# A one-core token mixer with attention and expert feed-forward: input loads on two buffers and spread over the samples, a new step order, and a reworked threshold search at the hand-over

## What was changed

The input sample has two buffers, and its load waits for the projections of the sample two back. At the start the load of the projection weights has a semaphore of its own, and the value weights are scaled later. The loads for the later stages are issued in six parts behind the AUG transfers of samples 1 to 4. The step orders and PSUM banks are new. For the last sample, M_PV and M_ROW begin with their first part, and the logits move to the selection's buffer through two queues ahead of the row store. The epsilon of the layernorm is added by VectorE instead of GpSimd. In the selection the current threshold is no longer kept in a column of its own but derived from the candidates; the sum of the probabilities moves into the search; and the two place arrays are summed by TensorE in PSUM as they are transposed.

```diff
@@ -58,37 +58,36 @@
 ORDER_TEXT = {
     "pe": """
-P1.1@2 P1.7@2 DEN@1 V@2 DEN_T@1 OT.0@1 OT.1@1 NM@2 M_TR.1 M_TR.3 M_TR.2 M_TR.0 A_K@3 P2.0@2
-P2.2@2 M_PV M_XNT@1 P2.1@2 P2.6@2 A_Q@3 M_HIDK.0@1 M_HIDK.1@1 M_HIDE.0@1 M_HIDE.1@1 M_KQ@1
-P2.3@2 P2.4@2 M_ROW M_E.1@1 M_E.0@1 M_LG P2.5@2 P1.6@3 M_LGT M_S1.0@1 P2.7@2 P1.0@3 M_S1.1@1
-P1.2@3 P1.5@3 PV.0@2 P1.3@3 P1.4@3 PV.1@2
+M_S1.1@-1 P1.2@1 P1.5@1 PV.0 P1.3@1 P1.4@1 PV.1 P1.1@1 P1.7@1 V@1 DEN OT.0 OT.1 DEN_T NM@1
+M_TR.1@-1 M_TR.3@-1 M_TR.2@-1 M_TR.0@-1 A_K@2 P2.2@1 P2.0@1 M_PV@-1 M_XNT A_Q@2 P2.3@1 P2.1@1
+M_HIDK.0 M_HIDK.1 P2.4@1 M_HIDE.0 M_HIDE.1 M_KQ P2.6@1 M_ROW@-1 M_E.0 M_E.1 P2.5@1 P1.6@2
+M_LG@-1 M_S1.0 P2.7@1 M_LGT@-1 P1.0@2
 """,
     "act": """
-M_EXP.0 PV_CP.1@1 DEN_CP@1 V_CP.1@2 V_CP.0@2 NM_CP@2 M_TR_CP.1 M_TR_CP.3 M_TR_CP.2 M_TR_CP.0
-PART1.3@3 PART1.2@3 EXP.0@2 EXP.2@2 PART2.3@3 PART2.2@3 M_XNT_CP@1 EXP.6@2 PART1.0@3 PART1.1@3
-M_HIDK_R.0@1 M_HIDK_R.1@1 EXP.1@2 PART2.0@3 M_HIDE_R.1@1 M_HIDE_R.0@1 PART2.1@3 EXP.3@2 M_ROW_CP
-EXP.4@2 M_LG_CP EXP.5@2 EXP.7@2 M_EXP.2@1 M_EXP.1@1 M_EXP.3@1 PV_CP.0@2
+M_EXP.3@-1 PV_CP.0 M_EXP.1@-1 M_EXP.0@-1 PV_CP.1 V_CP.1@1 DEN_CP V_CP.0@1 NM_CP@1 M_TR_CP.1@-1
+M_TR_CP.3@-1 M_TR_CP.2@-1 M_TR_CP.0@-1 PART1.2@2 PART1.3@2 EXP.2@1 PART2.2@2 EXP.0@1 PART2.3@2
+M_XNT_CP PART1.0@2 EXP.1@1 PART1.1@2 M_HIDK_R.0 M_HIDK_R.1 PART2.0@2 EXP.3@1 M_HIDE_R.1
+M_HIDE_R.0 EXP.4@1 EXP.6@1 M_ROW_CP@-1 PART2.1@2 EXP.5@1 M_LG_CP@-1 EXP.7@1 M_EXP.2
 """,
     "dve": """
-MAX.6@2 M_LGT_CP@-1 M_MAX.2 MAX.0@2 M_MAX.1 MAX.2@2 MAX.5@2 M_MAX.3 MAX.3@2 MAX.4@2 M_MAX.0
-MAX.1@2 MAX.7@2 SPLIT@2 RDEN@1 NORM.0@1 NORM.1@1 ADD.0@1 ADD.1@1 M_STAT@1 REST.3@3 REST.2@3
-M_XN@1 M_H2 M_STAT2 REST.0@3 REST.1@3 M_XN2 M_KT@1 M_QT@1 M_E_B.1@1 M_E_B.0@1
+M_MAX.3@-1 MAX.2@1 MAX.5@1 M_MAX.1@-1 M_MAX.0@-1 MAX.4@1 MAX.3@1 MAX.1@1 MAX.7@1 SPLIT@1 RDEN
+NORM.0 NORM.1 ADD.0 ADD.1 M_STAT REST.2@2 REST.3@2 M_XN M_H2@-1 M_STAT2@-1 REST.0@2 REST.1@2
+M_XN2@-1 M_KT M_QT M_E_B.0 M_E_B.1 MAX.6@2 M_MAX.2 M_LGT_CP@-1 MAX.0@2
 """,
     "pool": """
-SUM.0@2 STACK.3@3 M_RSTD2 STACK.2@3 STACK.0@3 STACK.1@3 SUM.2@2 SUM.1@2 SUM.3@2 M_HRES@1
-M_RSTD@2
+SUM.2 STACK.1@1 SUM.1 SUM.3 M_RSTD STACK.2@2 SUM.0@1 M_RSTD2@-1 STACK.3@2 M_HRES STACK.0@2
 """,
     "sp": """
-STORE_H@-2 STORE_ROW@-2 LOAD_X@3 AUG@2
+LOAD_X@3 STORE_H@-2 STORE_ROW@-2 AUG@2
 """,
 }
 BANK_TEXT = """
-A_K=3,2 A_Q=2,1 DEN=0 DEN_T=3 M_E.0=1 M_E.1=2 M_HIDE.0=2 M_HIDE.1=3 M_HIDK.0=3 M_HIDK.1=0 M_KQ=0
-M_LG=3 M_LGT=3 M_PV=0 M_ROW=3 M_S1.0=1,2 M_S1.1=3,0 M_TR.0=1 M_TR.1=3 M_TR.2=0 M_TR.3=2 M_XNT=3
+A_K=3,2 A_Q=2,1 DEN=3 DEN_T=3 M_E.0=2 M_E.1=0 M_HIDE.0=2 M_HIDE.1=1 M_HIDK.0=3 M_HIDK.1=0 M_KQ=3
+M_LG=3 M_LGT=3 M_PV=0 M_ROW=1 M_S1.0=1,2 M_S1.1=3,0 M_TR.0=1 M_TR.1=3 M_TR.2=0 M_TR.3=2 M_XNT=3
 NM=2 OT.0=0 OT.1=1 P1.0=5 P1.1=5 P1.2=4 P1.3=4 P1.4=5 P1.5=5 P1.6=5 P1.7=4 P2.0=5 P2.1=4 P2.2=4
-P2.3=4 P2.4=5 P2.5=4 P2.6=5 P2.7=4 PV.0=2 PV.1=3 V=2,1
+P2.3=5 P2.4=4 P2.5=4 P2.6=5 P2.7=4 PV.0=2 PV.1=0 V=2,1
...
-    c["search"] = np.tile(np.concatenate(
-        [(np.arange(1, 4) - 0.5 * SEARCH_UNIT[i] / SEARCH_STEP[i]) * SEARCH_STEP[i]
-         for i in range(len(SEARCH_STEP))] + [PASS_AT]).astype(np.float32)[None, :], (P, 1))
+    at = [np.arange(1, 4) * SEARCH_STEP[i] - 0.5 * SEARCH_UNIT[i]
+          for i in range(len(SEARCH_STEP))]
+    moves = [at[i] - at[i - 1] if i % (HIGH_BITS // 2) else at[i]
+             for i in range(HIGH_BITS // 2)]
+    moves += [at[HIGH_BITS // 2]] + [at[i] - at[i - 1] for i in range(HIGH_BITS // 2 + 1, len(at))]
+    c["search"] = np.tile(np.concatenate(moves + [PASS_AT]).astype(np.float32)[None, :], (P, 1))
...
+        xT = sb("xT", [P, 2, L])
         part1 = sb("part1", [P, 4, L], BF16)
         rest = sb("rest", [P, 4, L])
...
@@ -433,6 +440,10 @@
             for i in range(LOOP_END, B - OFF_MIN):
                 turn(i)
+        LATER = (1, 1, 1, 2, 3, 4)
+        for t in LATER:
+            assert not LOOP_FIRST <= t - off_of["AUG", 0] < LOOP_END
+
         w_in_s = [sem(f"w_in{s}") for s in range(2)]
...
+            load(stack_in, ((w_stack[:, :, :], A["w_stack"].rearrange("j p n -> p j n")),))
             def load_rest():
+                load(coef_in, ((coef[:, :], A["coef"]),))
                 load(const_in, (
-                    (coef[:, :], A["coef"]), (w_v[:, :], A["w_v"]),
+                    (ident[:, :], A["ident"]), (w_v[:, :], A["w_v"]),
                     (mixw[0:C, 0:1],
                      A["alpha"].rearrange("(a n) -> a n", a=1).to_broadcast([C, 1])),
                     (mixw[C:P, 0:1],
@@ -482,27 +492,36 @@
             def load_x(t, k):
-                if exists(t):
-                    sp.wait_ge(one_full, linear(full_count, per_turn["ONE"], "A_K", 0, t, 1))
-                    sp.sem_inc(sp_waits, 1)
-                    sp.wait_ge(one_full, linear(full_count, per_turn["ONE"], "V", 0, t, 1))
-                    sp.sem_inc(sp_waits, 1)
-                sp.dma_start(xT[:, :], A["x"][bass.ds(t, 1), :, :].rearrange("a n l -> (a n) l"))\
-                    .then_inc(x_in, 16)
+                if exists(t, 2):
+                    for name in ("A_Q", "A_K", "V"):
+                        sp.wait_ge(one_full, linear(full_count, per_turn["ONE"], name, 0, t, 2))
+                        sp.sem_inc(sp_waits, 1)
+                sp.dma_start(xT[:, buf(t), :], A["x"][bass.ds(t, 1), :, :].rearrange("a n l -> (a n) l"))\
+                    .then_inc(x_in[buf(t)], 16)
                 if isinstance(t, int) and t == 0:
                     load_rest()
-            def load_later_parts():
-
-                for dst, n in ((group, "group"), (before, "before"), (expert, "expert"),
-                               (search, "search"), (tok_col, "tok_col"),
-                               (tok_row, "tok_row")):
+            def load_selection(parts):
+
+                for dst, n in parts:
                     with nc.allow_non_contiguous_dma(reason="one column, once"):
                         sp.dma_start(dst[:, :], A[n]).then_inc(sel_in, 16)
-                sp.dma_start(iota[:, :, :].rearrange("p n c -> p (n c)").bitcast(I32),
-                             A["iota"].to_broadcast([P, HI * NC * B // 2])).then_inc(sel_in, 16)
+
+            def load_later_parts(t):
+
+                if t == LATER[0]:
+                    load_selection(((group, "group"), (before, "before")))
+                if t == LATER[1]:
+                    load_selection(((expert, "expert"), (search, "search")))
+                if t == LATER[2]:
+                    load_selection(((tok_col, "tok_col"), (tok_row, "tok_row")))
+                if t == LATER[3]:
+                    sp.dma_start(iota[:, :, :].rearrange("p n c -> p (n c)").bitcast(I32),
+                                 A["iota"].to_broadcast([P, HI * NC * B // 2]))\
+                        .then_inc(sel_in, 16)
                 for e in range(2):
-                    load_expert(sp, e, e)
+                    if t == LATER[4 + e]:
+                        load_expert(sp, e, e)
             def aug(t, k):
@@ -511,8 +530,8 @@
                 sp.dma_start(q_st[MAX_ROW:MAX_ROW + 6, buf(t), :, :]
                              .rearrange("r p (c q) -> r (p c) q", q=P),
                              nm_T[:, :]).then_inc(aug_in, 16)
-                if isinstance(t, int) and t == B - 1:
-                    load_later_parts()
+                if isinstance(t, int):
+                    load_later_parts(t)
...
@@ -521,25 +540,28 @@
                 sp.dma_start(dst, h2[:, :, :]).then_inc(h2_out, 16)
             def store_row(m, k):
-                if isinstance(m, int) and m == B - 1:
+                final = isinstance(m, int) and m == B - 1
+                if final:
                     sp.wait_ge(lgT_out, 16 * (B - 1))
                     for j in range(NC):
                         sp.dma_start(lgs[0:(B - 1) * E, j * P:(j + 1) * P],
                                      lg_d[0:B - 1, j, 0:E, :]).then_inc(sel_in, 16)
+                    sp.wait_ge(lgT_ok, after("M_LG_CP", m))
+                    sp.sem_inc(sp_waits, 1)
+                    for j in range(SP_LGS):
+                        sp.dma_start(lgs[m * E:(m + 1) * E, j * P:(j + 1) * P],
+                                     lgT[j * ROWS:j * ROWS + E, :]).then_inc(sel_in, 16)
                 sp.wait_ge(xn2_ok, after("M_XN2", m) * NC)
                 sp.sem_inc(sp_waits, 1)
                 sp.wait_ge(rowlg_ok, after("M_LGT_CP", m))
                 sp.sem_inc(sp_waits, 1)
                 dst = tab_d[bass.ds(m * L, L), :].rearrange("(c p) n -> p c n", p=P)
                 sp.dma_start(dst, row[:, :, :]).then_inc(row_out, 16)
+                if final:
+                    return
                 sp.wait_ge(lgT_ok, after("M_LG_CP", m))
                 sp.sem_inc(sp_waits, 1)
-                if isinstance(m, int) and m == B - 1:
-                    for j in range(NC):
-                        sp.dma_start(lgs[m * E:(m + 1) * E, j * P:(j + 1) * P],
```

(168 more changed lines are left out.)

## The computation

```python
h = tok(x, w1..w12, alpha, gamma)                    # 16 samples of 512 x 128
h = h + attn(layernorm(h), We1, be1, We2, be2, Wk1, bk1, Wk2, bk2)
h = h + ffn(layernorm(h), Wr, W1, b1, W2, b2)
...
# tok: four softmax attentions per sample over 512 tokens, head width 8, value width 64
scores = jnp.einsum('bld,bmd->blm', q, k) / scale
return jnp.einsum('blm,bmd->bld', jax.nn.softmax(scores, axis=-1), v)
...
# attn: two-layer projections (128 -> 256 -> 128), then one softmax attention, 512 x 512 per sample
embs = jax.nn.relu(x @ We1 + be1) @ We2 + be2
kq = jax.nn.relu(x @ Wk1 + bk1) @ Wk2 + bk2
...
# ffn: each of 8 experts picks the 1024 tokens (of 8192) with the largest probability
probs = jax.nn.softmax(x_flat @ Wr, axis=0)
vals, idx = jax.lax.top_k(probs.T, 1024)
h = jax.nn.gelu(jnp.einsum('ecd,edf->ecf', x_flat[idx], W1) + b1[:, None, :], approximate=False)
out_e = jnp.einsum('ecf,efd->ecd', h, W2) + b2[:, None, :]
output = jnp.zeros_like(x_flat).at[idx.reshape(-1)].add((vals[..., None] * out_e).reshape(-1, 128))
```

## Where the time went without the edit

| | before |
|---|---|
| device time, median of 3 | 900.31 us (898.57 to 901.92) |
| profiled execution, its own time | 901.42 us |
| span of its profile | 899.6 us |
| mean granted TensorE clock | 0.932 of full speed |
| busy: TensorE | 779.9 us (87%) |
| busy: VectorE / ScalarE / GpSimd | 554.0 / 478.3 / 514.0 us |
| moved by DMA | 30.67 MB, mean 34 GB/s |

### Its profile

How to read it: one execution, slowest core, us unless ns; L and a number is a source line. 1 busy time by engine, 2 the same in 40 slices (tenths; PEclk the granted TensorE clock), 3 DMA queues, 4 the chain that set the end, 5 groups by cost and what they waited for, 6 DMA issues and landing times.

```text
span 899.6 us, 14708 instructions
## 1 busy us (share of the span) xinstructions
PE 779.9 (87%) x4538; PEld 455.8 (51%) x4538; DVE 554.0 (62%) x1290; ACT 478.3 (53%) x787; POOL 514.0 (57%) x377
## 2 busy tenths in 40 slices
PE   3589999999999999999999996874779999998741
PEld 0223654654644544544545543542558877775531
DVE  3366888788788788788788783454885551322100
ACT  3526866866857857757758753431312543253330
POOL 2348458458458458468468462500005687888885
PEclk9999999999999999999999998995985887899766
DMA  2000010110110110110100105011001324445332
GB/s 51 12 13 1 13 41 1 41 40 1 41 40 2 39 39 0 39 30 9 39 27 12 41 7 152 17 31 33 0 1 33 65 43 69 69 68 98 39 39 27
DMA packets 48416, 30.67 MB, mean 34 GB/s; under 512 B 10349, under 2 KB 43885, under 8 KB 48237
## 3 DMA queue, kind: packets, MB, share of 16 engines
q1 hardware_dynamic: 37100, 21.37, 8.6%
q0 software_dynamic: 11264, 8.66, 7.2%
HBM read 15.98 MB, written 13.83 MB: 33 GB/s over the span
## 4 chain that ended last, share of the span: by engine, by line
PE 57%; POOL 15%; issue 11%; DVE 10%; DMA 2%; ACT 2%; SPq 2%; POOLq 0%; DVEq 0%; ACTq 0%
PE mmisc L1085 13%; POOL out L1583 9%; PE tmisc L1150 6%; PE mmisc L1104 5%; POOL g_sb L1575 5%; PE mmisc L937 4%; DVE nmax L773 3%; PE scores L1043 3%; PE tmisc L1116 3%; PE mmisc L1014 3%; PE tmisc L937 3%; PE scores L1060 3%; DVE flags L1389 2%; PE scores L1306 2%; PE mmisc L1031 2%
## 5 line engine op out<-in xcount | busy, mean ns | idle before, releaser
L773 DVE TENSOR_REDUCE nmax<-scores 128x2 f32<-128x1024 f32 x128 | 151.7, 1219 | 51.2 <-PE scores L1043 51.2
L592 POOL TENSOR_TENSOR p_sum<-p_sum,pT 128x1024 f32<-128x1024 f32 x64 | 149.9, 2353 | 5.7 <-POOL p_sum L592 5.7
L685 ACT ACTIVATE pT<-scores 128x1024 f32<-128x1024 f32 x128 | 129.5, 1030 | 14.0 <-PE scores L1060 13.3
L1085 PE MATMUL mmisc<-pT,v_sb 128*64 128x512 f32 x512 | 119.3, 609 | 1.0 <-issue 1.0
L1583 POOL DMA_INDIRECT out<-y,idx x64 | 104.0, 1625 | 24.7 <-issue 22.1
L1575 POOL DMA_INDIRECT g_sb<-table_scratch,idx x64 | 64.0, 1001 | 83.4 <-issue 82.7
L583 POOL TENSOR_TENSOR p_sum<-pT 128x1024 f32<-128x1024 f32 x32 | 75.6, 2364 | 50.9 <-ACT pT L685 50.8
L600 POOL TENSOR_SCALAR rstd<-var 128x4 f32<-128x4 f32 x32 | 6.2, 193 | 170.3 <-DVE var L830 170.3
L1631 ACT ACTIVATE hT<-scores,b 128x512 f32<-128x512 f32 x64 | 43.3, 687 | 100.6 <-PE scores L1707 100.6
L1717 PE MATMUL tmisc<-w,hT 128*128 128x128 f32 x512 | 65.5, 289 | 14.2 <-ACT hT L1631 14.2
L1717 PEld LDWEIGHTS tmisc<-w,hT 128*128 128x128 f32 x512 | 62.5, 203 | 18.9 <-ACT hT L1631 18.9
(11 more groups left out here) (185 smaller groups left out, 1581.6 us busy)
## 6 DMA issues: line engine op xcount, KB each, us to landing
table_scratch<-row SPq DMA_DIRECT2D x16, 272.0 KB, 2.6
xT<-in_x SPq DMA_DIRECT2D x16, 256.0 KB, 2.6
out<-h SPq DMA_DIRECT2D x16, 256.0 KB, 2.4
w<-in_w SPq DMA_DIRECT2D x16, 256.0 KB
iota_sb<-in_iota SPq DMA_DIRECT2D x1, 1024.0 KB
g_sb<-table_scratch,idx POOLq DMA_INDIRECT x64, 2.5
out<-y,idx POOLq DMA_INDIRECT x64, 3.3
logits_scratch<-lgT SPq DMA_DIRECT2D x15, 64.0 KB, 2.1
```

The lines of the kernel that those rows point to most:

```text
L592: nc.gpsimd.tensor_tensor(p_sum[:, 2 * p:2 * p + 2, :], p_sum[:, 2 * p:2 * p + 2, :], pT[:, kc, 2 * p:2 * p + 2, :], ALU.add).then_inc(sum ...
L685: nc.scalar.activation(pT[:, kc, 2 * p:2 * p + 2, :], s_ps[BANKS["P2", k][0] - 4][:, :, :], ACT.Exp, scale=SC_T).then_inc(p_ok, 1)
L773: nc.vector.tensor_reduce(nmax[:, at:at + 2], s_ps[BANKS["P1", k][0] - 4][:, :, :], AX.X, ALU.max, negate=True).then_inc(max_ok, 1)
L1085: last = nc.tensor.matmul(ps[h * C:(h + 1) * C, :], v_sb[:, kc, a, :], pT[:, kc, a, :], start=kc == 0, stop=kc == NC - 1)
```

## A guess before measuring

TensorE, busy 424.18 of 428 us, was taken to bound the steady stretch, and chains of waits the ends and selection. Gains there summed to 16.9 us, less 0.9 for early loads, stated as giving 884.3 us, range 874 to 893.

## On the chip

The kernel now needs 1.2% more time.

| | before | after |
|---|---|---|
| device time, median of 4 | 899.44 us (897.92 to 901.92) | 910.65 us (908.97 to 911.63) |
| profiled execution, its own time | 901.42 us | 911.63 us |
| span of its profile | 899.6 us | 909.8 us |
| mean granted TensorE clock | 0.932 | 0.927 |
| busy: TensorE / VectorE | 779.9 / 554.0 us | 782.7 / 588.0 us |

The ratio is 1.012 with a 95% interval of 1.0089 to 1.0151: the kernel is slower, by some 11 us. All times here are of fast executions. Where the time went is seen best between marks that both traces have: the copy that ends the maxima of a sample (nm_T, sixteen of them), and the first instruction of the selection (rmax).

What follows compares the result with a forecast made beforehand.

Steps and rivals of the forecast that it cites:

- its work there stays the same, so the new order can win or lose little: Steady stretch, 112 to 540 us: TensorE busy 424.18 of 428 us with unchanged work, so order matters little.
- The way to the other side: Steady stretch: order opens gaps, 1.5 us per sample in 12 samples, costing 18 us, about 902; slower chance 0.03.
- Start: Pipeline start: value-weight load and scaling leave the path, some 2.6 us; second buffer removes sample 1's exposed load, 2.5 us.
- Early loads in the way: Early samples: the loads moved there get in the way of AUG transfers, 0.9 us taken off the gains.
- Late loads out of the drain: Drain: late loads on SyncE's queue precede an awaited store of h; spreading them over early samples returns 5 us.
- the last sample's steps: Last sample: M_PV per part hides about 1.4 us, M_ROW 0.8, epsilon 0.3, logits on two queues 1.8.
- Selection: Selection: zrow and reciprocal steps save 0.5 us, threshold update left out 1.3 in 13 steps, place sum 0.7.
- The last 200 us: End of kernel: untouched, but clock 0.84 there and 0.59 in preceding list sums; shifted work can move either some us.

## Review

### Why the prediction was wrong

The forecast was 884.3 us, from gains at both ends and in the selection, with the new order counted as neutral. The kernel took 910.65 us. The gains came; the new order and bank tables cost more than all of them.

**Main cause.** The new order and bank tables cost 29.3 us: with the old tables and all the rest of the change the kernel took 881.31 us, and with the new tables alone in the kernel before it took 930.16 us, 29.9 us more than before. The largest part of it is a collision of VectorE with GpSimd. The two normalisations are fast single-input VectorE instructions from SBUF to SBUF, 0.34 us for 128 elements when GpSimd is quiet. In the steady stretch of the kernel after, 46 of 48 pieces of the second one (row) were held, and each of these ended 0.08 or 0.09 us behind the end of a GpSimd instruction. The new tables put two GpSimd steps, the copy h_res and a sum p_sum of 2.35 us, into just the place where the four row pieces run, so they took 4.92 us in the turn that was looked at, against 1.95 us in one of before, and TensorE's transposes of them waited up to 1.6 us in 10 of 12 turns. With the rows written in a form that runs beside GpSimd (0.40 us a piece in the middle of its instructions), or with GpSimd's two steps put back behind, the kernel took 897.7 and 897.8 us: 13 us of the 29.3. The same collision of the first normalisation while the pipeline fills (four pieces in 4.00 us, TensorE idle for 5.78 us, and then a granted clock of 0.69 over 7 us) is worth another 4.1 us: with both normalisations in the other form the kernel took 893.6 us. The Trainium skill ("SBUF — State Buffer", SBUF: two separate sides) says that VectorE's two-port modes and GpSimd share a port pair as an exclusive lock that is held for a whole instruction. The traces agree: 0.34 us alone, up to 2.39 us beside a p_sum of 2.35 us.

**Where the rest of the 29.3 us is.** From 893.6 to 881.3 us there are 12.3 us left. Between the two profiles (891.6 and 880.5 us of span) 6.5 us lie between the maxima of the first and of the last sample, as small waits of TensorE of 0.3 us a turn each, for the reciprocal of the softmax sums (rden) and for the copy of the logits, and others; 3.9 us lie in the drain, between TensorE's last transposes of xn and the last copy of the transposed rows (30.0 against 26.1 us); 1.4 us lie ahead of the first maxima, and 0.7 us came back at the end. Removing the two 0.3 us waits by putting their steps back opened one of 0.5 us for p_sum, and the kernel took 901.1 us against 897.8 without that edit. Its profile has the 13 turns 6.8 us longer, the ends of the pipeline 6.8 us shorter, and the unchanged part from the selection on 4.8 us longer. So which step of the tables costs what is open, and the order and the bank tables were never changed apart.

**The step that failed: "its work there stays the same, so the new order can win or lose little".** TensorE was busy for 99% of the steady stretch, and I took this as a sign that an order can't do much. It only says that an order can't win much. It sets no bound to what an order can lose: here 1.4 us a turn were lost in 13 turns (461.7 against 443.2 us), 4.6 us in the turn from sample 1 to 2 and 3.8 us in the drain. The way to the other side that the prediction named, gaps of 1.5 us per sample, was the right one, and its size in the steady stretch was right (18 us predicted, 18.5 us measured); its 902 us were 9 us too low. The chance given to a slower kernel was 0.03, and nothing in the prediction lays VectorE's and GpSimd's lists beside each other.

**The gains, by the run with the old tables** (18.9 us less than before, where the prediction had a net 16.0):

- *Start, 5.1 us predicted (value weights off the path, second input buffer).* The maxima of sample 0 came 2.0 us and the turn to sample 1 took 2.6 us less: 4.6 us. Right.
- *Early loads in the way, 0.9 us.* The turns from sample 1 to 15 took 476.7 us instead of 474.2, 2.5 us more. Almost all of it lies in two of the turns with such loads: from sample 1 to 2 (33.5 instead of 32.2 us) and from 3 to 4 (35.0 instead of 33.9 us). In the second VectorE waited 2.2 us for a store of h and TensorE 0.9 us behind it, so the loads were in the way of that store, where the prediction named the AUG transfers; the cause of the first is open. The term was 1.6 us too small.
- *Late loads out of the drain, 5 us, and the last sample's steps, 4.3 us.* The drain became 13.8 us shorter. In the kernel before, VectorE waited 7.5 us for a store of h and TensorE 6.3 us for VectorE behind it; both waits are gone. So the loads were worth some 6 us by TensorE's wait, and the steps of the last sample the rest; no run parts the two. The waits that were forecast to go are gone, and the two terms together were 4.5 us too low.
- *Selection, 2.5 us.* The part from the first selection instruction to the end became 3.2 us shorter, but that figure is loose: in six kernels with the new selection this part took 277.2 to 282.0 us. The search alone, from its first to its last flags, became 1.0 us shorter (36.5 against 37.5 us), where 1.3 us were predicted. In the search the start of cand and that of the next flags are 0.19 us apart, where they were 0.29 us, as predicted. The chain of waits of the kernel after:

```profile
638.50 0.17 DVE cand L1456
638.67 0.02 issue
638.69 1.43 DVE flags L1426 x4
```

- *The last 200 us.* They were named as uncertain by their clock. Its mean there was 0.84 before and after, and these 200 us explain nothing of the 11 us. Still it moves the time: in the six kernels the part from the selection to the end held 96.7 us at the lower clock where it took 277.6 us, and 107.9 us where it took 282.0 us.

### What to carry to other kernels

Where TensorE is 99% busy in a software pipeline, a new order is judged by the lists of the helper engines side by side: look in the timeline at which VectorE instructions run beside which GpSimd instructions, and at what waits for them. One line of the profile is enough to raise the alarm, a group whose mean is far above that of the same shape elsewhere (1187 against 341 ns). And when a change has an order in it and other parts, price them apart: here 29 us of loss covered 19 us of gain.
